# Zero products at the head of a cross-attention kernel: nine and two instead of six and four

### What is the reference?

```python
def layer0(x1, x2):                      # x1 = x, x2 = context, (16, 128, 256)
    q = einsum('bcn,dc->bnd', x1, Wq) + bq          # d = 16
    k = einsum('bcn,dc->bdn', x2, Wk) + bk[:, None]
    v = einsum('bcn,dc->bdn', x2, Wv) + bv[:, None]
    attn = softmax(einsum('bnd,bdm->bnm', q, k), axis=2)
    return einsum('bcm,bnm->bcn', v, attn) + x1

def layer1(x, context):
    for i in (1, 2):
        x = x + cross_attention_i(layer_norm_i(x), context)   # 16 heads x 128, one bias key and value
    h = layer_norm_mlp(x)
    return x + gelu(h @ w_fc1 + b_fc1) @ w_fc2 + b_fc2        # 256 -> 1024 -> 256
```

### What does the change do?

Two numbers in TensorE's list change: the `fill` ahead of the context has nine products instead of six, the one behind the layer-0 keys two instead of four. In all there is one product more. No other engine's list changes.

```diff
 ORDER = {
     "tensor": """
-        fill 6, context, l0_keys, fill 4, l0_queries 0, l0_queries 1, l0_values, l0_scores 0, l0_scores 1, k
+        fill 9, context, l0_keys, fill 2, l0_queries 0, l0_queries 1, l0_values, l0_scores 0, l0_scores 1, k
         0, k 1, l0_transposes 0, l0_transposes 1, l0_out 0, l0_out 1, k 2, k 3, k 4, k 5, norm_out 0 0,
```

### What does the profiler show before the change?

One profiled execution on the slowest core, in us unless ns is written; L12 is line 12 of the kernel. 1 busy time (PEld: TensorE's weight loads), 2 busy tenths in 40 slices (PEclk: granted clock), 3 DMA queues, 4 the chain that ended last, 5 costly groups with the idle time before them and its releaser, 6 DMA issues.

```text
span 157.2 us, 3266 instructions; the slowest of 8 cores (155.0 to 157.2 us)
## 1 busy us (share of the span) xinstructions
PE 152.2 (97%) x1174; PEld 144.9 (92%) x1174; DVE 107.1 (68%) x203; ACT 97.5 (62%) x250; POOL 74.9 (48%) x66
## 2 busy tenths in 40 slices
PE   7799999999999999999999999999999999999993
PEld 6489899999898998989899999999989999999992
DVE  0149397656566967699994694564688797757981
ACT  3159778666767877986254265269987693715440
POOL 1203956588829290719905210379893133301700
PEclk9999999999999999999999999999999999999999
DMA  3999966999619195843996025043000002500001
GB/s 95 200 323 294 336 136 202 309 290 267 193 28 337 41 292 175 293 178 62 282 355 239 0 71 202 0 133 104 33 4 0 0 4 56 211 4 2 0 0 67
DMA packets 8023, 22.87 MB, mean 146 GB/s; under 512 B 832, under 2 KB 2368, under 8 KB 7880
## 3 DMA queue, kind: packets, MB, share of 16 engines
q1 hardware_dynamic: 7464, 22.15, 45.2%
q10 hardware_dynamic: 544, 0.52, 1.1%
HBM read 22.15 MB, written 0.52 MB: 144 GB/s over the span
## 4 chain that ended last, share of the span: by engine, by line
PE 95%; DMA 3%; ACT 0%; DVE 0%; issue 0%
PE bank L438 28%; PE bank L591 14%; PE bank L426 14%; PE bank L557 9%; PE bank L581 9%; PE bank L618 5%; PE bank L568 4%; PE bank L626 4%; DMA cin<-ctx_in 3%; PE bank L532 1%; PE bank L490 1%; PE bank L474 1%; PE bank L497 1%; PE bank L539 1%; PE bank L484 1%; PE bank L504 1%
## 5 line engine op out<-in xcount | busy, mean ns | idle before, releaser
L709 ACT ACTIVATE prob<-bank,nmax 128x129 f32<-128x129 f32 x64 | 22.8, 378 | 9.7 <-DVE nmax L837 8.3
L405 POOL TENSOR_TENSOR prob<-prob,rinv 128x512 f32<-128x512 f32 x16 | 17.9, 1118 | 22.5 <-DVE rinv L844 22.5
L301 POOL TENSOR_TENSOR wq_lo<-raw,wq_hi 128x1024 fp32r<-128x1024 f32 x6 | 14.3, 2388 | 11.6 <-ACT wq_hi L655 11.6
L301 POOL TENSOR_TENSOR wk_lo<-raw,wk_hi 128x1024 fp32r<-128x1024 f32 (+1 forms) x5 | 11.1, 2218 | 14.9 <-ACT wk_hi L655 14.9
L557 PE MATMUL bank<-kT,qT 128*128 128x129 f32 x128 | 16.9, 275 | 0.0
L581 PE MATMUL bank<-pT,v 128*128 128x128 f32 x128 | 16.9, 275 | 0.0
L301 POOL TENSOR_TENSOR wv_lo<-raw,wv_hi 128x1024 fp32r<-128x1024 f32 x6 | 14.3, 2390 | 4.4 <-ACT wv_hi L655 4.4
L837 DVE TENSOR_REDUCE nmax<-bank 128x2 f32<-128x258 f32 x32 | 12.8, 421 | 5.0 <-PE bank L557 4.7
L581 PEld LDWEIGHTS bank<-pT,v 128*128 128x128 f32 x128 | 15.8, 191 | 0.3
L829 DVE SCALAR_TENSOR_TENSOR qT<-bank,bq_scaled 128x512 f32<-128x512 f32 x16 | 11.0, 686 | 7.3 <-PE bank L438 7.2
L557 PEld LDWEIGHTS bank<-kT,qT 128*128 128x128 f32 x128 | 15.8, 191 | 0.2
(11 more groups left out here) (103 smaller groups left out, 383.6 us busy)
## 6 DMA issues: line engine op xcount, KB each, us to landing
raw<-w_all SPq DMA_DIRECT2D x33, 512.0 KB, 6.2
bv_less_bias_v<-bv_less_bias_v_rows SPq DMA_DIRECT2D x8, 256.0 KB, 6.1
v<-fc_in SPq DMA_DIRECT2D x1, 1024.0 KB, 4.9
raw<-w_all SPq DMA_DIRECT2D x2, 256.0 KB, 6.9
bo_rows<-bo_all SPq DMA_DIRECT2D x1, 384.0 KB, 6.7
cin<-ctx_in ACTq DMA_DIRECT2D x1, 256.0 KB, 4.1
x<-x_in ACTq DMA_DIRECT2D x1, 256.0 KB, 5.4
bv_less_bias_v_rows<-v SPq DMA_DIRECT2D x1, 256.0 KB
```

The costliest lines, as they stand in the source:

```text
L301: eng.tensor_tensor(w_lo, src, w_hi.bitcast(f32), ALU.subtract).then_inc(lo_count((kind, n))[0], 1)
L405: pool.tensor_tensor(prob[:, u % 2, :, 0:P], prob[:, u % 2, :, 0:P], rinv[:, u % 2, :].unsqueeze(2).to_broadcast([P, HG, P]), ALU.mult).th ...
L709: last = act.activation(prob[:, u % 2, h, :], score_ps[half][:, j * TS:(j + 1) * TS], ACT.Exp, bias=nmax[:, u % 2, half, j:j + 1], accum_o ...
```

### How fast was the old version?

| | before |
|---|---|
| time, median of 3 runs | 158.74 us (158.66 to 159.12) |
| profiled execution: its time | 159.22 us |
| its span, slowest core (core 3) | 157.2 us |
| spans, cores 0 to 7 | 155.4, 156.7, 155.1, 157.2, 155.0, 155.2, 156.7, 156.4 us |
| TensorE busy, core 3 | 152.2 us (97%) |
| VectorE, ScalarE, GpSimd busy | 68%, 62%, 48% |
| chain that ended last: TensorE, DMA | 95%, 3% |
| granted TensorE clock by the page | 0.999 to 1.000 on all cores |

### What happened to the run time?

The kernel now needs 0.95% less time.

The changed kernel takes 157.56 us, against 159.04 us for the kernel before in the same comparison (median of 5 runs each). The ratio is 0.9905, with a 95% interval of 0.988 to 0.9931: faster by 0.95%, or 1.48 us.

A forecast was written before the change was run, and what follows sets the result against it. TensorE, busy 97% of the span, was taken as the bound. Layer-1 keys at 5.1 + 5.97 - 0.45 = 10.6 us instead of 12.32 gave 158.74 - 1.7 = 157.0 us, range 156.4 to 158.2 us.

The forecast's parts named there:

- the slowest core is decided before the layer-1 keys: After the first layer-1 key products, cores 3 and 0 both need 144.9 us to their end; they differ in pace before.
- the sum: Start of layer-1 keys on the slowest core: 5.1 + 5.97 - 0.45 = 10.6 us instead of 12.32, 1.7 us earlier.
- closing the gap makes every core turn to full pace early: With no idle time ahead of the context transposes, every core turns fast at the latest where core 0 did.
- the core with the longer gap turns later: Ahead of the context transposes, core 3 idled 0.99 us, core 0 0.57 us; the longer gap turned fast later.
- nothing behind them waits long for data: Behind the earlier layer-1 keys no long data wait follows, so the whole 1.7 us comes off 158.74 us.
- The way to the other side: Pace not following the gap, transposes up to 0.5 us later, shorter block's 0.85 us not won: 159.2 us; slower, chance 0.04.

### Why was the prediction right?

The main cause of the measured 0.95%: in the kernel before, TensorE ran out of zero products up to 1.14 us before the context landed. Behind this idle gap it kept on some cores to half pace, which shows in equal instructions: eight 128x128 zero instructions lasted 1.91 us there and 1.05 us at full pace. On the four cores of the profiled execution where half pace held until 9 to 10 us the span was 156.4 to 157.2 us, on the others 155.0 to 155.4. Nine products fill the gap. With the products ahead raised to nine and nothing else changed, the kernel took 158.08 us against 159.12 (ratio 0.9932, interval 0.9905 to 0.9958), which is 0.7 of the 0.95%. With only the products behind the layer-0 keys cut from four to two, it took 158.74 us (ratio 0.9997, interval 0.997 to 1.0025). What the shorter block adds once the gap is closed, about 0.3 points, is within the noise.

**That the slowest core is decided before the layer-1 keys: right for the kernel before.** The forecast used 144.9 us from these keys to the end of a core. Before, the four cores above 156 us all had 144.7 to 144.9 us there. After the change the weights of these keys have a part in it, as the sum below shows.

**That closing the gap makes every core turn to full pace early: right.** The pair of 128x512 layer-0 key instructions lasted over 1.8 us on five cores before and on none after; the longest took 1.47 us, in a second profile of the changed kernel 1.67 us. The forecast had every core at full pace by the end of this pair, and so it was in both. The pair alone overstates it, as it also begins later behind more zeros (5.90 us on the slowest core); the stronger sign is that no core after the change was at half pace beyond 7.4 us in either profile, where four cores before were until 9 us or later. With the products ahead cut to three, the pair was slow on all eight cores and the kernel took 159.76 us (ratio 1.0054, interval 1.003 to 1.0078). Three amounts ahead, three results in the same order.

**That the core with the longer gap turns later: too simple.** The forecast compared two cores, with gaps of 0.99 and 0.57 us. Core 5 of the same execution had the longest gap of all and was fast right behind it. Its timeline for TensorE in the kernel before (start us, us, instructions; L484 the context transposes, L490 the key pair; in brackets the gap):

```profile
core 5 of [0, 1, 2, 3, 4, 5, 6, 7], span 155.2 us
...
5.11 0.63 PE L484 MATMUL bank<-ident,cin 128*128 128x128 f32 x4 [1.14 <-DMA cin<-ctx_in]
5.58 1.02 PE L490 MATMUL bank<-cin,l0w_sb 128*80 128x512 f32 x2
```

Between executions the slow cores change places: over 22 executions of the kernel before, each of the eight cores was the slowest at least once. With six products ahead and two behind, three of the four cores with a gap of over 1 us turned late and none of the four with a gap of at most 0.23 us did, though all eight ran the same number of products; so it is the gap and not their number that goes with the late turn. A gap makes a late turn likelier, not certain; with eight cores and the slowest one counted, likelier is enough. Why one core with a gap turns early and another late stays open. The Trainium skill, in "TensorE: Matmul & The Clock Gate", Part 1: The HAM clock gate, says that half rate is the default until activity releases it, and that the monitor of this activity does not start with the kernel, so the turn shifts from run to run. The traces agree: in one execution of the changed kernel, with no gap at all, cores still turned at different times, one before its transposes at 4.6 us (0.60 us for four instructions) and one inside its key pair after 5.90 us.

**The sum: right in mechanism, a little large.** It put the layer-1 keys of the slowest core at 10.6 us instead of 12.32 and took 1.7 us off. They started at 10.32 us, 2.0 us earlier, because the pace turned inside the key pair and not behind it; but the stretch from there to the end was 145.4 to 145.5 us on every core after, not 144.9. The two misses cancel in part, which is luck. The mis-sized term is "nothing behind them waits long for data", set at zero and worth about 0.5 us. The kernel before already showed it on the two cores whose context came first: 145.8 and 145.5 us for this stretch.

One part is seen: the third group of key products, which needs the low part of the weights, waits for GpSimd and starts 11.69 - 10.32 = 1.37 us behind the first, where core 3 before took 13.29 - 12.32 = 0.97 us. Its start fell from 13.29 to 11.69 us, by 1.6 us, the end of TensorE's last instruction from 154.6 to 153.1 us, by 1.5; the rest is lost in small pieces on the way, none over 0.1 us. GpSimd's wait is one for the weights: they landed at 9.6 us, ScalarE split them until 10.28 us and GpSimd until 11.64 us. This can also limit what the shorter block gives: with nine products ahead and four behind, the third group started at 11.75 us at the latest, only 0.06 us later (in the second profile of the changed kernel, where the weights came sooner, it started at 11.35 us).

The span of the slowest core thus fell by 1.4 us and the time by 1.5. The rest of the distance between 157.0 and 157.56 us is the starting point: the forecast counted from 158.74 us, and with two more runs the median of the kernel before is 159.04 us.

**The way to the other side did not come.** The forecast's path to a slower kernel had the extra zeros delay the transposes and a wait for x use up what the shorter block saves. Both parts are in the trace, small: transposes at 5.04 us instead of 4.17 on the core that had been earliest, and waits for x of 0.16 and 0.42 us on two cores. The three cores with a fast key pair before had spans of 155.0 to 155.2 us, and 155.4 to 155.8 us after, and two of them were now the slowest; as cores change places between executions, how much of this the delay cost cannot be read from it. It is well under the 157.2 us of the slowest core before. On one of them, core 4, the layer-1 keys had waited 0.45 us for the weights before the change.

**What is left.** The chain on the slowest core after starts with the transfer of the first layer-1 weights. The kernel with this transfer issued one place earlier, ahead of the parameters', and with GpSimd's split of them moved up too took 158.05 us against 157.41 for the changed kernel beside it; on its slowest core x landed at 8.7 us, and the layer-0 queries waited 1.08 us for it. With the transfer alone moved up, the parameters became the late ones (6.5 to 8.3 us from issue to landing against 3.5 to 4.5) and the kernel took 158.43 us. The Trainium skill, in "DMA: Bandwidth & Descriptors", Queues, rings and completion order, says that each DMA engine takes turns between the queues that have work. x and the weights are on different queues here, and x late where the weights are issued early fits that; it is one profiled execution, and how the engines shared their time was not measured.

### What carries over to other kernels?

Products on zeros ahead of the first data should last until the data is there on the slowest core: a gap of up to 1.1 us between them and the first real products cost 1.5 us of the slowest span in the mean (157.3 against 155.8 us with three more zero products and nothing else changed; the median time fell by 1.0 us), while the delay of up to 0.9 us on cores whose data came early cost less than that. Look at all cores of an execution, and at the duration of equal instructions, before tuning the head of a kernel whose time is that of its slowest core. When a chain begins with a transfer, moving that transfer up may only make another the late one: here the parameters, 2.7 to 4.9 us later on every core, and perhaps x.

### What did the hardware show beyond that?

The granted clock in the page did not show the half pace. For core 3 of the kernel before, the stretch from 1 to 10 us reads a clock of 1.00 (after busy times, the column ahead of the DMA share):

```profile
core 3: us, PE busy (x) PEld busy (x) DVE busy (x) ACT busy (x) POOL busy (x), PEclk, DMA share, GB/s
1.00:10.00 9.00, 7.96 (x28) 6.36 (x29) 1.44 (x2) 2.77 (x4) 1.44 (x8) 1.00 0.81 203
```

Yet the four context transposes in it took 0.88 us from their start to that of the next group (4.96 to 5.84 us), where on core 2 of the changed kernel they took 0.44 us (5.04 to 5.48 us); and eight zero instructions took 1.91 us, against 1.05 us on a core at full pace. A factor of two is that of the clock's two levels, 1.2 and 2.4 GHz. At the start of this kernel the durations tell the pace; the column does not.
